# The gate product of the next tile ahead of the turned rows in a three-stage decoder layer

**Profiler page.** The page is one execution under the profiler, slowest core; times in us unless marked ns, Lnnn a source line. Parts: engine busy times, 40 slices in busy tenths (PEclk is TensorE's granted clock), DMA queues, the critical chain, the costliest instruction groups (busy, mean ns, idle before and its releaser), DMA issues.

```text
span 669.7 us, 10592 instructions
## 1 busy us (share of the span) xinstructions
PE 617.0 (92%) x3136; PEld 481.9 (72%) x3136; DVE 513.3 (77%) x1414; ACT 299.8 (45%) x505; POOL 176.4 (26%) x215
## 2 busy tenths in 40 slices
PE   5969999999999999999999995899999999997785
PEld 5758888888888888888888874567667667764552
DVE  5788677768767767867776879688998998998476
ACT  5742643553453363364355363444444444432126
POOL 0333101010010010010101023556455455534405
PEclk9989999999999999999999997899999999999889
DMA  9600000001000000110100043433233233220006
GB/s 361 214 0 17 32 1 32 32 1 31 31 0 31 31 2 30 31 31 0 31 31 2 17 143 105 100 95 95 65 94 92 65 87 85 63 62 20 1 0 251
DMA packets 20335, 40.40 MB, mean 60 GB/s; under 512 B 3952, under 2 KB 4848, under 8 KB 20304
## 3 DMA queue, kind: packets, MB, share of 16 engines
q1 hardware_dynamic: 20304, 40.04, 19.8%
HBM read 23.25 MB, written 4.19 MB: 41 GB/s over the span
## 4 chain that ended last, share of the span: by engine, by line
PE 60%; DVE 24%; issue 8%; POOL 4%; ACT 2%; DVEq 1%; DMA 1%; POOLq 0%; ACTq 0%; SPq 0%
PE ps L421 17%; PE ps L423 17%; PE ps L422 17%; DVE spec L1096 4%; PE ps L593 3%; DVE picked L1114 3%; DVE top L1103 2%; DVE tstat L1286 1%; PE ps L722 1%; PE ps L552 1%; DVE shifted L1109 1%; POOL rstd L1532 1%; DVE cross L1089 1%; POOL wgt L1597 1%; DVE x L1067 1%
## 5 line engine op out<-in xcount | busy, mean ns | idle before, releaser
L1358 ACT ACTIVATE side<-mag,search 128x1376 int8<-128x1376 f32 x64 | 92.5, 1445 | 18.6 <-DVE search L887 13.8
L1350 ACT ACTIVATE s<-ps 128x1376 f32<-128x1376 f32 x16 | 21.1, 1321 | 149.0 <-PE ps L423 146.0
L421 PE MATMUL ps<-wdh,sth 128*128 128x512 f32 (+1 forms) x176 | 72.4, 411 | 0.0
L423 PE MATMUL ps<-wdh,stl 128*128 128x512 f32 (+1 forms) x176 | 70.3, 399 | 0.0
L422 PE MATMUL ps<-wdl,sth 128*128 128x512 f32 (+1 forms) x176 | 69.8, 396 | 0.0
L421 PE MATMUL ps<-wuh,xsh 128*128 128x512 f32 (+1 forms) x168 | 64.6, 385 | 0.0
L423 PE MATMUL ps<-wgh,xsl 128*128 128x512 f32 (+1 forms) x168 | 62.1, 370 | 0.0
L422 PE MATMUL ps<-wgl,xsh 128*128 128x512 f32 (+1 forms) x168 | 62.1, 370 | 0.0
L423 PE MATMUL ps<-wuh,xsl 128*128 128x512 f32 (+1 forms) x168 | 62.1, 370 | 0.0
L422 PE MATMUL ps<-wul,xsh 128*128 128x512 f32 (+1 forms) x168 | 62.1, 369 | 0.0
L421 PE MATMUL ps<-wgh,xsh 128*128 128x512 f32 (+1 forms) x168 | 62.1, 369 | 0.0
(11 more groups left out here) (228 smaller groups left out, 1583.2 us busy)
## 6 DMA issues: line engine op xcount, KB each, us to landing
vhat<-vhat SPq DMA_DIRECT2D x32, 256.0 KB, 3.6
x_all<-xT_dram SPq DMA_DIRECT2D x16, 256.0 KB, 2.8
x_all<-x_dram SPq DMA_DIRECT2D x16, 256.0 KB, 2.7
cx<-ctx_in_dram SPq DMA_DIRECT2D x16, 256.0 KB, 2.8
khat<-khat SPq DMA_DIRECT2D x32, 128.0 KB, 2.3
out_dram<-tout SPq DMA_DIRECT2D x16, 256.0 KB, 2.0
x_all<-w_gateT_dram SPq DMA_DIRECT2D x4, 688.0 KB, 6.2
x_all<-w_upT_dram SPq DMA_DIRECT2D x4, 688.0 KB, 6.3
```

The costliest lines, as they stand in the source:

```text
L421: nc.tensor.matmul(out_ap, lhsT=a[0], rhs=b[0], start=start, stop=False)
L423: return nc.tensor.matmul(out_ap, lhsT=a[1], rhs=b[0], start=False, stop=stop)
L1350: nc.scalar.activation(s[:, p], ps_gate[:, 0:I], ACT.Silu).then_inc(silu_done, 1)
L1358: nc.scalar.activation(side[:], mag[:, p], ACT.Sign, bias=thr[:], scale=-1.0, accum_out=balance[:]).then_inc(balanced, 1)
```

**Starting point.**

| what | number |
|---|---|
| median of three runs | 672.66 us |
| the profiled execution, its span | 671.48 us, 669.7 us |
| TensorE busy | 617.0 us, 92% of the span |
| VectorE busy | 513.3 us, 77% |
| ScalarE busy | 299.8 us, 45% |
| one Silu of a tile (L1350, ScalarE) | 1321 ns, x16 |
| one weighing (L1358, ScalarE) | 1445 ns, x64 |
| one copy of turned blocks (L1341, ScalarE) | mean 515 ns |
| one low half of turned blocks (L978, VectorE) | mean 601 ns |
| the cut of a tile (L967, VectorE) | 1593 ns, x16 |

**Task.**

```python
s = silu(einsum('bsh,ih->bsi', x, w_gate))            # 2048 rows, 512 -> 1376
_, idx = top_k(-abs(s), 688)                          # the smaller half of each row ...
s = s.at[rows, idx].set(0.0)                          # ... is set to zero
s = s * einsum('bsh,ih->bsi', x, w_up)
y = einsum('bsi,hi->bsh', s, w_down)                  # 1376 -> 512
x = layernorm(x + y)
```

**Modification.** The gate product of tile n+1 moves into iteration n, behind the up product of tile n and ahead of the turned rows and the down product of tile n-1; its last third runs between the first and the second group of turned blocks. Its input halves, `xg`, are kept in the last four of the eleven blocks of `st`, where the last turned blocks of a tile lie, so a tile's input is split twice: into `xg` and into `xs` (for the up product). On ScalarE, Silu of tile n+1 now stands between the copy of the second group of turned blocks and the last weighing of tile n, and the absolute values of tile n+1 at the iteration's end. On VectorE the norm of tile n-2 is applied behind the last move of the threshold.

```diff
 # TensorE
-                gate()
-                if isinstance(n, int) and n == 1:
-                    up(0)
-                    up(1)
-                    up(2)
+                late = isinstance(n, int) and n == 1
+                up(0)
+                if not late:
                     count_far()
+                up(1)
+                up(2)
+                if late:
+                    count_far()
+                gate_next(0)
+                gate_next(1)
+                if not late:
                     turn_sparse(0)
-                else:
-                    count_far()
-                    up(0)
-                    up(1)
+                gate_next(2)
+                if late:
                     turn_sparse(0)
-                    up(2)
                 turn_sparse(1)
                 down(0, 4)
                 turn_sparse(2)
                 down(4, KI)
...
+                def gate_next(g):
+                    if not a or isinstance(n, int) and n == NT - 1:
                         return
+                    if g == 0:
+                        pe.wait_ge(xg_hi, n + 1)
+                        pe.wait_ge(xg_lo, n + 1)
+                        pe.wait_ge(silu_done, n + 1)
+                    wide(xg, wg, ps_gate, g, gate_done)
 # VectorE
                 times_up(0)
                 if a and not first:
                     search_move(0)
-                split_sparse(0)
                 times_up(1)
                 if a and not first:
                     search_move(1)
-                split_sparse(1)
                 times_up(2)
+                split_sparse(0)
                 if a:
                     search_move(2)
+                split_sparse(1)
+                if a:
+                    search_move(3)
                 split_sparse(2)
                 if d and late:
                     norm1_apply()
-                if a:
-                    search_move(3)
 # ScalarE
             def split_x(n):
+
+                wait(act, up_done, n * NG)
                 act.wait_ge(xt_in, n * 16 + 16)
...
+                nc.scalar.copy(xs[0][:], xt).then_inc(xs_hi, 1)
+
+            def split_x_gate(n):
+
+                act.wait_ge(xt_in, n * 16 + 16)
+                if isinstance(n, int) and n == 2:
+                    act.wait_ge(gate_done, 2 * NG)
+                wait(act, down_done, n - 2)
+                nc.scalar.copy(xg[0], xt).then_inc(xg_hi, 1)
+
+            def silu(n, p):
+                act.wait_ge(gate_done, n * NG + NG)
+                wait(act, sparse, n - 1)
+                nc.scalar.activation(s[:, p], ps_gate[:, 0:I], ACT.Silu).then_inc(silu_done, 1)
+
+            def magnitude(n, p):
+                act.wait_ge(silu_done, n + 1)
+                nc.scalar.activation(mag[:, p], s[:, p], ACT.Abs, accum_out=mag_sum[:]).then_inc(mag_done, 1)
...
-                    if isinstance(n, int) and n == 1 and r == 1:
-                        act.wait_ge(up_done, 2 * NG)
+                    if r == 1 and gate_next:
+                        act.wait_ge(gate_done, n * NG + 2 * NG)
...
+                if gate_next:
+                    split_x_gate(n + 1)
                 if a:
-                    silu()
                     weigh(0)
+                    weights(2 * KD)
+                    weigh(1)
+                    weights(2 * KD + 1)
+                if gate_next and not (isinstance(n, int) and n == 0):
+                    split_x(n + 1)
+                if a:
+                    weigh(2)
+                if isinstance(n, int) and n == 0:
+                    split_x(1)
                 copy_st(0)
-                if a:
-                    if isinstance(n, int) and n == 0:
-                        split_x(1)
-                    weigh(1)
-                copy_st(1)
-                if a:
-                    weights(2 * KD)
-                    if not isinstance(n, int) or 0 < n < NT - 1:
-                        split_x(n + 1)
-                    weigh(2)
...
+                copy_st(1)
+                if gate_next:
+                    weights(2 * KD + 2)
+                    if isinstance(n, int) and n == 0:
+                        weigh(3)
+                        weights(2 * KD + 3)
+                    silu(n + 1, 1 - p)
+                if a and not (isinstance(n, int) and n == 0):
+                    weigh(3)
...
                 copy_st(2)
-                if a:
-                    weights(2 * KD + 1)
-                    weigh(3)
-                    weights(*range(2 * KD + 2, PIECES))
+                if gate_next:
+                    magnitude(n + 1, 1 - p)
+                    weights(*range(2 * KD + 4, PIECES))
```

More of the change, by code:

```diff
@@ L71 @@
 EXACT_BITS = 31
-LOW_SHARES = range(2 * KD, 2 * KD + 4), range(2 * KD + 4, PIECES)
 START_STEPS = 1 + 3 * len(DAMP)
@@ L148, in build @@
         st = [sb(f"st{h}", [P, KI, P], F32R, one) for h in "hl"]
-        xs_second = [h[:, KI - KD:] for h in st]
+        xg = [h[:, KI - KD:] for h in st]
         below = sb("below", [P, I], I8, one)
@@ L245, in build @@
         cx_in = [sem("cx_in0"), sem("cx_in1")]
-        xt_hi = sem("xt_hi")
-        xt_lo = sem("xt_lo")
+        xs_hi = sem("xs_hi")
+        xs_lo = sem("xs_lo")
+        xg_hi = sem("xg_hi")
+        xg_lo = sem("xg_lo")
         gate_done = sem("gate_done")
@@ L448, in load_tile @@
             def load_tile(n):
-                wait(sp, xt_lo, n)
+                wait(sp, xs_lo, n)
                 sp.dma_start(xt, xT[n]).then_inc(xt_in, 16)
-                load_residual(n - 2)
+                if not isinstance(n, int) or n >= 3:
+                    load_residual(n - 3)
             def load_residual(t):
@@ L464, in _ @@
                 load_piece(j)
-            sp.wait_ge(xt_lo, 1)
+            sp.wait_ge(xs_lo, 1)
             sp.dma_start(xt, xT[1]).then_inc(xt_in, 16)
@@ L479, in _ @@
                 load_tile(i * 2 + 1)
+            load_residual(NT - 3)
             load_residual(NT - 2)
@@ L535, in _, with first_wide @@
         def _(pe):
+            def first_wide(w, bank, j, done):
+                for k in range(KD):
+                    wait_high(pe, j + k)
+                    for g in range(NG):
+                        cols = chunk(g)
+                        for half in xs:
+                            nc.tensor.matmul(bank[:, cols], lhsT=half[:, k], rhs=w[0][:, k, cols], start=(k == 0 and half is xs[0]), stop=False)
+                    pe.wait_ge(piece_lo, j + k + 1)
+                    for g in range(NG):
+                        cols = chunk(g)
+                        mm = nc.tensor.matmul(bank[:, cols], lhsT=xs[0][:, k], rhs=w[1][:, k, cols], start=False, stop=(k == KD - 1))
+                        if k == KD - 1:
+                            mm.then_inc(done, 1)
@@ L536, in iteration1, with wide @@
             def iteration1(n, p, a, c, d):
-                def wide(w, bank, g, done):
+                def wide(x_in, w, bank, g, done):
                     cols = chunk(g)
-                    xs_n = xs_second if isinstance(n, int) and n == 1 else xs
                     for k in range(KD):
-                        mm = three(bank[:, cols], [h[:, k] for h in xs_n], [h[:, k, cols] for h in w], k == 0, k == KD - 1)
+                        mm = three(bank[:, cols], [h[:, k] for h in x_in], [h[:, k, cols] for h in w], k == 0, k == KD - 1)
@@ L543, in wide @@
                     mm.then_inc(done, 1)
[L545 to L558, removed]
@@ L560, in gate @@
-                def gate():
-                    if not a:
-                        return
-                    pe.wait_ge(xt_hi, n + 1)
-                    pe.wait_ge(xt_lo, n + 1)
-                    wait(pe, silu_done, n)
-                    if isinstance(n, int) and n == 0:
-                        first_wide(wg, ps_gate, 0, gate_done)
-                    else:
-                        for g in range(NG):
-                            wide(wg, ps_gate, g, gate_done)
+                def gate_next(g):
+                    if not a or isinstance(n, int) and n == NT - 1:
+                        return
+                    if g == 0:
[3 more added lines that the diff above has]
+                    wide(xg, wg, ps_gate, g, gate_done)
@@ L579, in up @@
                     else:
-                        wide(wu, ps_up, g, up_done)
+                        if g == 0:
+                            pe.wait_ge(xs_hi, n + 1)
+                            pe.wait_ge(xs_lo, n + 1)
+                        wide(xs, wu, ps_up, g, up_done)
                 def turn_sparse(r):
@@ L816, in iteration2 @@
                     delayed_sum()
+            pe.wait_ge(xs_hi, 1)
+            pe.wait_ge(xs_lo, 1)
+            first_wide(wg, ps_gate, 0, gate_done)
             phase1(pe, iteration1)
@@ L1320, in split_x @@
             def split_x(n):
+                wait(act, up_done, n * NG)
                 act.wait_ge(xt_in, n * 16 + 16)
[L1322 to L1326, removed]
```

(58 more changed lines are left out.)

**Effect.** New time over old: 1.0622, so slower.

The changed kernel takes 713.99 us (712.91 to 715.51, 4 runs) against 672.29 us beside it; the ratio is 1.0622 with a 95% interval of 1.0597 to 1.0647. The profiled span grows from 669.7 to 711.3 us.

What follows compares the result with a forecast made beforehand. The prediction took a loop through the threshold search to bound the kernel: 13.75 plus 12.05 us, about 25.8 a tile, 1.6 over TensorE's. Fourteen tiles give 22 us of loss, hence 694 us, range 682 to 706.

Steps and rivals of the forecast that it cites:

- TensorE never idles there, so the change can win only at the start: Middle of the first stage: 244 matmuls in 50 us, 24.2 us a tile, none removed; only start waits of 4.6 and some 2 us winnable.
- A second loop, through the search, takes over and TensorE waits at the second turning in each tile: Loop closing through the threshold search: 23.8 us before, about 25.8 after, 1.6 us over TensorE's time a tile.
- The step from the third to the fourth weighing: Third weighing 1.55, copy 0.6, low half and hand-over 0.75, second turning 0.65, its copy 0.5, Silu 1.36 us, in series.
- Two rounds of weighing and moving take 4.9 us: Start of the search: a weighing reaches the move in 1.57 us, move and hand-over take about 0.86, twice.
- A turn takes 25.8 us, each of 14: Loop through the search: 13.75 us from first weighing to search's end plus 12.05 to the next tile's first weighing.
- Nothing else moves: Outside the 14 tiles: only their 22 us was counted as loss; the start's filled wait was to gain nothing.
- Silu ahead of the fourth weighing: ScalarE, between the second turning's copy and the fourth weighing: 1.36 us in series, the weighing starting at 10.3 us instead of 9.0.

**Why the prediction had the side and the mechanism, and missed the size.**

The prediction was 694 us with a range of 682 to 706; the kernel takes 714 us.

**Main cause.** The threshold of a row is searched in four rounds of weighing (ScalarE) and moving (VectorE). The change puts three of the four weighings ahead of the first copy of the turned (transposed) blocks on ScalarE, and the low halves behind the second, third and fourth move on VectorE. The loop from one tile's cut to the next then passes through a copy, a low half, the second turning, its copy and Silu between the third and the fourth weighing, and takes 26.74 us a tile against 24.15, which is what TensorE needs for its matmuls. In 14 tiles that is 36.3 of the 41.6 us. With only that order put back, and the early gate and the second input split kept, the kernel takes 677.08 us and a tile 24.32; with only that order put into the old kernel it takes 754.53 us.

- **"TensorE never idles there, so the change can win only at the start": right.** The wait of 4.6 us for the first cut shrank to 0.7. As foretold, it gained nothing: the first cut came 1.7 us later, not earlier.
- **"A second loop, through the search, takes over and TensorE waits at the second turning in each tile": right.** TensorE waits 35.9 us there in 16 places. The step from the third to the fourth weighing was put at 5.4 us and took 5.31.
- **"Two rounds of weighing and moving take 4.9 us": this step failed.** They took 5.99. The sum took a move's length from the old kernel. There GpSimd's subtraction for the up product's input starts behind the second move, and most of it falls into a time in which VectorE waits for ScalarE:

```profile
246.25 1.29 POOL L1535 TENSOR_TENSOR xsl<-x_all,xsh 128x512 fp32r<-128x512 f32 x1 [9.57 <-ACT xsh L1326]
...
247.55 0.15 DVE L894 TENSOR_SCALAR search<-search 128x1 f32<-128x1 f32 x1 [0.84 <-ACT side L1358]
```

In the change it starts in the same instant as the second move's last instruction, which takes 1.29 us in place of 0.22. With the split alone put later that instruction was short again, the two rounds took 4.92 us, and the kernel took 694.68 us.

- **"A turn takes 25.8 us, each of 14": mis-sized, by errors that partly cancel.** Without the long instruction a turn measured 25.3, so the other steps and hand-overs were counted some 0.5 us too long; with it, 26.35. In five turns TensorE's granted clock fell after its wait (0.50 to 0.66 in stretches of 2 to 2.6 us), the third turning came 1.6 us later than otherwise, and the turn took up to 27.7. A wait was priced as only its own length. In 14 turns the long instruction adds 15.0 us to the forecast and the clock some 6.5, and the steps counted too long take back some 8: 36.3 us of loss in place of 22.
- **"Nothing else moves": implied, and wrong by 5 us.** The first cut is 1.7 us later. That goes with the rest of the change (the early gate and its second input split), not with the order: the first cut comes at 44.43 us with only the order put into the old kernel (44.63 before), and at 47.10 with only the order put back. The step from the fifteenth to the last cut takes 3.4 us more, and that goes with the order, as it takes 26.93 us with the order put back (26.97 before). TensorE waits 7.48 us at the end of the stage, its granted clock is 0.55 from 430 to 437 us, and the third turning comes 5.9 us behind the second (436.41 - 430.47), with the last search's end behind it:

```profile
430.47 1.08 PE L595 MATMUL ps<-ident,cand 128*128 128x128 f32 x4 [7.48 <-DVE stl L985]
436.41 0.49 PE L595 MATMUL ps<-ident,cand 128*128 128x128 f32 x3
```

That the kernel with the late split lands at 694.68 us, beside the forecast, is partly chance: its turn is shorter than forecast, and its start and end are longer.

Silu ahead of the fourth weighing, which the prediction counted into the loop, is in it but isn't what binds alone: with Silu behind that weighing the kernel took 707.09 us, and from the second turning to the end of the search it took only 0.27 us less. The third turning and Silu then ended at nearly the same time ahead of the third copy, so which of the two binds there isn't shown.

Left open: why the clock fell in some turns and not in others. The length of the wait doesn't decide it: in the change the clock fell after waits of 1.90 to 2.19 us in four tiles and held at 1.00 after 1.90, 2.01 and 2.21 us in three others, and with the order put into the old kernel it held once after 3.49 us. No kernel that sets this wait by itself was tried. Nor was it tried whether the early gate's place or its second input split makes the first cut late.

**What to carry to other kernels.**

Where TensorE is full, look for the second loop: follow one tile's work from engine to engine until it meets the same step of the next tile, and compare its length with TensorE's time a tile; here 23.8 us stood beside 24.2, and the reordering that made it 26.7 cost 36 us in 14 tiles. In an engine's queue, put what another engine is waiting for in between the steps of a long exchange, not behind three of them. When an instruction is moved, also check what runs beside it on the engine that it can block.

**What the runs showed that was not expected.**

A VectorE instruction on 128x1 elements can take over a microsecond: 1.29 us beside GpSimd's subtraction of 128x512, 0.22 otherwise, and both end together. In the kernel with the split of the input put later, the move's instructions with one tensor input (L901, L903, L904) stay at 0.14 to 0.21 us beside GpSimd, and the one with two (L906) is held. The Trainium skill, in SBUF — State Buffer, section Who interferes with whom, says that a VectorE instruction with two SBUF inputs contends with a GpSimd instruction that reads SBUF, that the ports they share are an exclusive lock, and that issue order decides who blocks. The trace agrees: an instruction that needs 0.22 us by itself is held for 1.07 us more.

It goes the other way too. In the kernel with the order of the copies, low halves and moves put back, VectorE and GpSimd in one turn:

```profile
282.69 1.58 DVE L919 SCALAR_TENSOR_TENSOR cand<-below,mag 128x1376 f32<-128x1376 int8 x1
...
284.37 1.09 DVE L922 TENSOR_SCALAR eights<-eights,search 128x8 f32<-128x8 f32 x1
```

```profile
282.98 2.45 POOL L1562 TENSOR_TENSOR stl<-x_all,sth 128x512 fp32r<-128x512 f32 x1 [7.18 <-ACT sth L1339]
```

GpSimd starts while VectorE's instruction with two inputs runs and takes 2.45 us in place of 1.29; then VectorE's L922 on 128x8 elements takes 1.09 us in place of 0.23, until GpSimd ends. L922 has one tensor input, as L901, L903 and L904 have, which were not held; why it is held isn't shown.

The second surprise is what a short wait of TensorE can cost besides itself: a wait of 1.90 us was followed by some 3 us at half the clock, which made a turn 1.3 us longer, while another wait of 1.90 us cost nothing besides itself.
